# Emitting a key at its first occurrence in a group, with four tail columns and a landing wait for each

### What does this kernel compute?

```python
src, dst = src[argsort(dst)], dst[argsort(dst)]          # setup_inputs
edge_index = stack([src, dst])
h = relu(layernorm(x)); x = x + L0(h, edge_index)        # segment_sum(x[row] * norm, col), three times
h = relu(layernorm(x)); x = x + L1(h, edge_weight, ...)  # segment_sum(feat[src] * weight, dst)
h = relu(layernorm(x)); x = x + L2(h, edge_index, ...)   # segment_sum(w * x[src], dst), K = 3
h = relu(layernorm(x)); x = x + L3(h, src, dst, ...)     # exp scores, segment_sum over rows
```

### What was edited?

A key is emitted at its first occurrence in a group: column j is compared with columns 0 to j. TAIL is 4, and tail column i is compared only with columns 0 to i of the next group. Each tail column has a semaphore of its own: GpSimd issues column 0 when the six body columns of the group before have landed, and column i + 1 when tail column i has landed. SLOTS goes from 12 to 18. The diff, without the changes of names alone:

```diff
-TAIL = 2
-OWN_AT = [sum(G - i for i in range(j)) * P for j in range(G + 1)]
+TAIL = 4
+BODY = G - TAIL
+OWN_AT = [sum(range(1, j + 1)) * P for j in range(G + 1)]
...
-SLOTS = 12
+SLOTS = 18
...
-    equal_tail, is_row = take([P, 2, TAIL, GE], BF16), take([P, 2, G, P], BF16)
+    equal_tail, is_row = take([P, 2, OWN_AT[TAIL]], BF16), take([P, 2, G, P], BF16)
...
             def compare_tail(g, b):
                 for i in range(TAIL):
                     ins = nc.vector.scalar_tensor_tensor(
-                        equal_tail[:, b, i, :], key_row[b], keys[:, bass.ds(g * G - TAIL + i, 1)], all_mask,
-                        ALU.is_equal, ALU.mult, accum_out=later_tail[:, b, i:i + 1])
+                        equal_tail[:, b, OWN_AT[i]:OWN_AT[i + 1]], key_row[b][:, 0:(i + 1) * P],
+                        keys[:, bass.ds(g * G - TAIL + i, 1)], masks[:, 0:(i + 1) * P], ALU.is_equal, ALU.mult, accum_out=next_tail[:, b, i:i + 1])
...
             def compare_own(g, b, more=True):
                 for j in range(G):
                     ins = nc.vector.scalar_tensor_tensor(
-                        equal[b][:, OWN_AT[j]:OWN_AT[j + 1]], key_row[b][:, j * P:GE], keys[:, bass.ds(g * G + j, 1)],
-                        own_mask[:, 0:GE - j * P], ALU.is_equal, ALU.mult, accum_out=later[:, b, j:j + 1])
+                        equal[b][:, OWN_AT[j]:OWN_AT[j + 1]], key_row[b][:, 0:(j + 1) * P], keys[:, bass.ds(g * G + j, 1)],
+                        masks[:, GE - j * P:GE + P], ALU.is_equal, ALU.mult, accum_out=earlier[:, b, j:j + 1])
...
             def add_up(g, b, carry=True):
                 for m in range(G):
                     sums = totals[:, b, 8 * m:8 * m + 6]
-                    for j in range(m + 1):
-                        at = OWN_AT[j] + (m - j) * P
+                    for j in range(m, G):
+                        at = OWN_AT[j] + m * P
...
                 if carry:
                     pe.wait_ge(carry_ready, g)
-                    for m in range(G):
-                        for i in range(TAIL):
-                            ins = nc.tensor.matmul(totals[:, b, 8 * m:8 * m + 6], equal_tail[:, b, i, m * P:(m + 1) * P],
+                    for m in range(TAIL):
+                        for i in range(m, TAIL):
+                            at = OWN_AT[i] + m * P
+                            ins = nc.tensor.matmul(totals[:, b, 8 * m:8 * m + 6], equal_tail[:, b, at:at + P],
...
-            def previous_landed(g):
-                pool.wait_ge(tail_landed, 16 * TAIL * g)
-                pool.sem_inc(groups_landed, 1)
-                pool.sem_inc(slots_free, 1)
+            def beside_tail(g, slot, end):
+
+                pool.wait_ge(body_landed, 16 * BODY * g)
+                pool.sem_inc(column_free, 1)
+                scatter(slot, range(1), body_landed)
+                for i in range(TAIL):
+                    pool.wait_ge(tail_landed[i], 16 * g)
+                    if i == TAIL - 1:
+                        pool.sem_inc(groups_landed, 1)
+                        pool.sem_inc(slots_free, 1)
+                    pool.sem_inc(column_free, 1)
+                    scatter(slot, range(i + 1, min(i + 2, end)), body_landed)
+
+            def scatter_tail(slot):
+                for i in range(TAIL):
+                    scatter(slot, range(BODY + i, BODY + i + 1), tail_landed[i])
 
             def group(g, slot):
                 begin(g)
-                pool.wait_ge(body_landed, 16 * BODY * g)
-                pool.sem_inc(group_taken, 1)
-                scatter(slot, range(TAIL), body_landed)
-                previous_landed(g)
-                scatter(slot, range(TAIL, BODY), body_landed)
-                scatter(slot, range(BODY, G), tail_landed)
+                beside_tail(g, slot, G)
+                scatter(slot, range(TAIL + 1, BODY), body_landed)
+                scatter_tail(slot)
...
             begin(NG - 1)
-            pool.wait_ge(body_landed, 16 * BODY * (NG - 1))
-            pool.sem_inc(group_taken, 1)
-            scatter((NG - 2) % SLOTS, range(rest), body_landed)
-            previous_landed(NG - 1)
+            beside_tail(NG - 1, (NG - 2) % SLOTS, rest)
```

More of the change, by code:

```diff
@@ L213, in tables_and_products @@
     carried, carried_parts = take([P, TAIL, 2], F32), take([P, TAIL, 2, 3], BF16)
-    later, later_tail, last_rel = take([P, 2, G], F32), take([P, 2, TAIL], F32), take([P, G], F32)
+    earlier, next_tail, first_rel = take([P, 2, G], F32), take([P, 2, TAIL], F32), take([P, G], F32)
     ones_bf, zero_bf = take([P, P], BF16), take([1, P], BF16)
-    ones_f, not_before, rows_iota = take([P, P], F32), take([P, P], F32), take([P, P], F32)
+    ones_f, not_after, rows_iota = take([P, P], F32), take([P, P], F32), take([P, P], F32)
     tiles_iota, partition = take([P, T], F32), take([P, 1], F32)
@@ L254, in tables_and_products @@
     in_degrees = slice(8 * G, 8 * G + T)
-    own_mask, all_mask = masks[:, 0:GE], masks[:, P:P + GE]
+    ones_mask = masks[:, 0:GE]
     row_numbers, tile_numbers = numbers[:, 0:P], numbers[:, P:P + T]
@@ L271, in tables_and_products @@
     extremes_ready, extremes_turned = sem("extremes_ready"), sem("extremes_turned")
-    needs_ready, group_started, group_taken = sem("needs_ready"), sem("group_started"), sem("group_taken")
+    needs_ready, group_started, column_free = sem("needs_ready"), sem("group_started"), sem("column_free")
     row_ready, first_keys = sem("row_ready"), sem("first_keys")
@@ L276, in tables_and_products @@
     totals_ready, totals_free = sem("totals_ready"), sem("totals_free")
-    later_added, last_found = sem("later_added"), sem("last_found")
+    tail_added, first_found = sem("tail_added"), sem("first_found")
     cells_ready, carry_step, carry_ready = sem("cells_ready"), sem("carry_step"), sem("carry_ready")
-    body_landed, tail_landed = sem("body_landed"), sem("tail_landed")
+    body_landed, tail_landed = sem("body_landed"), [sem(f"tail_landed{i}") for i in range(TAIL)]
     groups_landed, slots_free = sem("groups_landed"), sem("slots_free")
@@ L695, in _ @@
             nc.vector.memset(zero_bf[:], 0.0).then_inc(small_cleared, 1)
-            nc.vector.memset(masks[:, P:P + GE], 1.0).then_inc(masks_set, 1)
+            nc.vector.memset(ones_mask, 1.0).then_inc(masks_set, 1)
             link(nc.vector.memset(parts[:], 0.0))
@@ L723, in _ @@
             dve.wait_ge(pool_step, 8)
-            nc.vector.tensor_copy(masks[:, 0:P], not_before[:]).then_inc(masks_set, 1)
+            nc.vector.tensor_copy(masks[:, GE:GE + P], not_after[:]).then_inc(masks_set, 1)
             nc.vector.tensor_copy(row_numbers, rows_iota[:]).then_inc(masks_set, 1)
@@ L798, in choose_cells @@
                                         ).then_inc(totals_free, 1)
-                tail = slice(G - TAIL, G)
+                tail = slice(BODY, G)
                 if not final:
@@ L802, in choose_cells @@
                     nc.vector.scalar_tensor_tensor(
-                        carried[:], later[:, b, tail].unsqueeze(2).to_broadcast([P, TAIL, 2]), 1.0,
+                        carried[:], earlier[:, b, tail].unsqueeze(2).to_broadcast([P, TAIL, 2]), 1.0,
                         sums_of[:, tail], ALU.is_equal, ALU.mult).then_inc(carry_step, 1)
@@ L806, in choose_cells @@
                     dve.wait_ge(carry_step, 5 * g + 1)
[L807 to L813, removed]
+                    nc.vector.tensor_tensor(earlier[:, b, tail], earlier[:, b, tail], next_tail[:, 1 - b], ALU.add
+                                            ).then_inc(tail_added, 1)
+                    dve.wait_ge(tail_added, g + 1)
+                nc.vector.scalar_tensor_tensor(first_rel[:], earlier[:, b], 1.0, keys_rel[:, b], ALU.is_equal, ALU.mult
+                                               ).then_inc(first_found, 1)
+                dve.wait_ge(first_found, g + 1)
+                nc.vector.tensor_tensor(cell[:, at].rearrange("p a j -> p (a j)"), first_rel[:], dummy[:], ALU.add).then_inc(cells_ready, 1)
                 if not final:
@@ L1330, in _ @@
                                     pattern=[[-1, P]], channel_multiplier=1).then_inc(pool_step, 1)
-            nc.gpsimd.affine_select(out=not_before[:], in_=ones_f[:], compare_op=ALU.is_ge, fill=0.0, base=0,
-                                    pattern=[[1, P]], channel_multiplier=-1).then_inc(pool_step, 1)
+            nc.gpsimd.affine_select(out=not_after[:], in_=ones_f[:], compare_op=ALU.is_ge, fill=0.0, base=0,
+                                    pattern=[[-1, P]], channel_multiplier=1).then_inc(pool_step, 1)
             nc.gpsimd.iota(rows_iota[:], pattern=[[1, P]], base=0, channel_multiplier=0,
@@ L1352, in scatter @@
                         in_=amount[:, slot, j, :], in_offset=None, compute_op=ALU.add).then_inc(landed, 16)
-            BODY = G - TAIL
             def begin(g):
@@ L1360, in begin @@
                 pool.wait_ge(tiles_zeroed, need)
-            def previous_landed(g):
```

(18 more changed lines are left out.)

### Where does the old version spend its time?

How to read it: one execution, slowest core, us unless ns; L and a number is a source line. 1 busy time by engine, 2 the same in 40 slices (tenths; PEclk the granted TensorE clock), 3 DMA queues, 4 the chain that set the end, 5 groups by cost and what they waited for, 6 DMA issues and landing times. The chain is left out here.

```text
span 2409.2 us, 41312 instructions
## 1 busy us (share of the span) xinstructions
PE 1355.0 (56%) x13050; PEld 753.4 (31%) x13050; DVE 1785.5 (74%) x3954; ACT 636.8 (26%) x1822; POOL 1563.3 (65%) x1191
## 2 busy tenths in 40 slices
PE   2332223322323332332232677599999979999998
PEld 2222222222222222222222222143344433333334
DVE  8999999999999999999999000132321358999996
ACT  0000000012231332322111111010000238888884
POOL 1778888888888888888888677500000037878884
PEclk6555555555555555555555788699999988999997
DMA  5566666646666656664553999999997865333331
GB/s 202 164 164 188 182 176 164 164 110 164 168 167 211 164 164 190 172 184 110 130 142 63 341 368 368 327 366 359 395 397 295 326 169 161 106 103 105 107 106 50
DMA packets 253737, 481.44 MB, mean 200 GB/s; under 512 B 130709, under 2 KB 140092, under 8 KB 243932
## 3 DMA queue, kind: packets, MB, share of 16 engines
q1 hardware_dynamic: 113180, 229.09, 27.8%
q10 hardware_dynamic: 26000, 245.78, 25.5%
q0 software_dynamic: 114480, 5.67, 12.2%
HBM read 312.54 MB, written 167.91 MB: 199 GB/s over the span
## 5 line engine op out<-in xcount | busy, mean ns | idle before, releaser
L1350 POOL DMA_INDIRECT table<-held x782 | 1216.5, 1556 | 333.1 <-issue 307.5
L772 DVE SCALAR_TENSOR_TENSOR resident<-banks,ring,resident 128x1280 bf16<-128x1280 f32 (+9 forms) x790 | 694.2, 945 | 0.3 <-DVE ring L758 0.3
L1136 PE MATMUL banks<-ident,held 128*128 128x128 f32 x790 | 189.2, 426 | 880.1 <-DVE held L784 879.1
L1136 PEld LDWEIGHTS banks<-ident,held 128*128 128x128 f32 x790 | 157.6, 225 | 887.5 <-DVE held L784 886.0
L1545 DVE TENSOR_TENSOR att<-att,banks_d 128x1024 f32<-128x1024 f32 (+1 forms) x350 | 364.9, 1084 | 38.3 <-POOL att L1610 30.3
L1610 POOL TENSOR_SCALAR att<-att 128x1024 f32<-128x1024 f32 (+1 forms) x350 | 320.3, 934 | 86.5 <-ACT att L1513 86.4
L536 ACT ACTIVATE held<-held 128x128 f32<-128x128 f32 x575 | 172.0, 302 | 764.5 <-DMA weights_dram<-held 732.9
L1288 PE MATMUL banks<-ring,scaled 128*64 128x512 f32 x1120 | 300.2, 630 | 64.7 <-DMA ring<-counts_dram 43.8
L1513 ACT ACTIVATE att<-banks_d 128x1024 f32<-128x1024 f32 (+1 forms) x350 | 302.3, 915 | 80.6 <-PE banks_d L1633 80.5
L1398 POOL DMA_DIRECT2D parts_dram<-scaled x7 | 5.5, 779 | 374.9 <-DVE scaled L984 374.5
L764 DVE SCALAR_TENSOR_TENSOR scaled<-banks,ring,resident 128x1280 bf16<-128x1280 f32 x156 | 235.7, 1548 | 16.8 <-PE banks L1136 13.6
(11 more groups left out here) (227 smaller groups left out, 1449.7 us busy)
## 6 DMA issues: line engine op xcount, KB each, us to landing
table<-acc ACTq DMA_DIRECT2D x100, 800.0 KB
held<-table ACTq DMA_DIRECT2D x24, 3200.0 KB
ring<-weights_dram SPq DMA_DIRECT2D x60, 1280.0 KB, 13.5
ring<-counts_dram SPq DMA_DIRECT2D x54, 1280.0 KB, 13.1
weights_dram<-held ACTq DMA_DIRECT2D x25, 1600.0 KB
counts_dram<-c_tile ACTq DMA_DIRECT2D x24, 1600.0 KB, 5.6
count<-counts_dram SPq DMA_DIRECT2D x150, 256.0 KB, 2.7
table<-held POOLq DMA_INDIRECT x782, 3.0
```

Of the source, the lines that this page charges most:

```text
L772: ins = nc.vector.scalar_tensor_tensor(equal[b][:, OWN_AT[j]:OWN_AT[j + 1]], key_row[b][:, j * P:GE], keys[:, bass.ds(g * G + j, 1)], own_ ...
L1136: ins = nc.tensor.transpose(key_row[b][:, j * P:(j + 1) * P], keys_now[:, b, j:j + 1].to_broadcast([P, P]), k["ident"][:])
L1350: nc.gpsimd.indirect_dma_start(out=table, out_offset=bass.IndirectOffsetOnAxis(ap=cell[:, slot, j:j + 1], axis=0), in_=amount[:, slot, j, ...
```

### How fast was the old version?

| | before |
|---|---|
| median of 3 runs | 2408.28 us (2406.88 to 2414.96) |
| profiled execution, span | 2409.2 us |
| scatters L1350 on GpSimd | 782, mean 1556 ns, 1216.5 us busy, 333.1 us idle before them |
| comparisons with the next group L764 on VectorE | 156, 235.7 us |
| comparisons in the group L772 on VectorE | 790, 694.2 us |
| last L772 starts | 1316.4 us |
| last L1350 starts | 1552.56 us |
| busy: TensorE, VectorE, GpSimd | 56%, 74%, 65% |

### What happened to the run time?

Run time went down by 0.77%.

| | before | after |
|---|---|---|
| median | 2410.64 us (2406.88 to 2414.96) | 2391.92 us (2388.29 to 2394.68) |
| ratio | | 0.9923, 95% interval 0.9908 to 0.9937 |
| span of the profiled execution | 2409.2 us | 2386.2 us |
| last comparison in a group starts on VectorE | 1316.4 us | 1235.8 us |
| last group ends on VectorE | about 1322 us | about 1243 us |

The change makes the kernel 0.6 to 0.9% faster, 18.7 us by the medians.

What follows compares the result with a forecast made beforehand. GpSimd's scatters were taken to set the pace: hidden landing waits give about 30 us, with small early stalls some 35, with less traffic for the last loads about 38, so 2370 us, range 2350 to 2392 us.

Steps and rivals of the forecast that it cites:

- What bounds the stage: While the edge tables are built, GpSimd sets the pace with 782 scatters, one every 1.86 us.
- VectorE saves 72 us: VectorE's tail comparisons take 2.18 us in place of 3.10 us: 0.92 us a group, 72 us in 78 groups.
- The first propagation then begins near 1250 us: TensorE's first propagation begins near 1250 us because VectorE saves 72 us; eighteen slots allow the lead.
- This start doesn't set the end: TensorE's earlier first propagation alone doesn't set the end; TensorE stands 15 us before going on at 1546.8 us with late tiles.
- Four tails hide all but 4 to 8 us of 36: In front of groups' first scatters, 7.4 us of tail scatters hide all but 4 to 8 of 36 us landing waits.
- The end moves by as much as the last scatter: TensorE's going on with the late tiles, then busy to the end, moves by the scatters' 35 us and a few more.
- 5 us from the early stalls and 3 us from less traffic: Small stalls before 1327 us raise the scatters' gain from 30 to 35 us; last loads meeting less traffic make about 38.
- The forecast's way to no gain: Streams starting 72 us sooner lengthen landings beyond 7.4 us; five waits stall 0.5 to 1 us in 17 groups: 2418 us.
- the term of 30 us: On GpSimd, hidden landing waits in front of groups' first scatters let the scatters end about 30 us sooner.

### Why the prediction had the direction right and the gain twice too large

The main cause of the measured gain: the kernel ends 865 us after the counts of table tile 23 are copied, that copy hangs on the landing of the 77th group of scatters (number 76), and four tail columns in place of two let GpSimd stand less in front of its groups. In the profiled executions the copy moved from 1543.18 to 1521.36 us, 21.8 of the 23.0 us by which the spans differ. With two tails put back and all else of the change kept, the copy came at 1534.82 us and the kernel took 2403.5 us, where the whole change takes 2391.9 and the kernel before 2410.6.

GpSimd's standing is the time that it stands still, beyond its usual gap of 0.30 us, until scatters have landed; streams are the loads of matrix tiles for the products. Forecast were 2370 us, a gain of 38 us on the 2408.3 us measured till then, in three terms: 30 us of standing hidden, 5 us of small stalls while the table is zeroed, 3 us from less traffic at the end. The measured time, 2391.9 us, lies at the upper edge of the range of 2350 to 2392 us, and the gain of 18.7 us is just under half of the forecast. Step by step:

- **What bounds the stage: right.** GpSimd's scatters, one in 1.86 us, set the pace of the table in all seven kernels that were measured. With the landing signal written six columns later the last scatter of group 76 fell back by 18.9 us and the load behind it by 4.0 more; the copy came 22.8 us later and the kernel took 2413.0 us.
- **VectorE saves 72 us: right, a little low.** It ended 79 us sooner, at 1243 us.
- **The first propagation then begins near 1250 us: wrong, and nearly free.** It began at 1293.7 us. The wait stands in VectorE's list:

```profile
DVE scale L899 <- ACT scale L575: 49.4, 1, 49.4
```

  ScalarE computes the square root of the degrees behind the split of a table tile in its program, and before the change VectorE waited only 0.35 us for it. With the root one tile sooner the first propagation began at 1249.7 us and the kernel took 2388.9 us, 3 us less.
- **This start doesn't set the end: right, with a margin that was thinner than it looked.** With VectorE held to a lead of twelve groups and not eighteen, the first propagation began at 1312.9 us, TensorE still stood 12.6 us before it went on with tile 23, and the time was 2392.8 us. With five tail columns and a start at 1315.2 us TensorE's early work held back the copy, and the time was 2400.4 us.
- **Four tails hide all but 4 to 8 us of 36: wrong, the step that failed.** 16.5 us were left. The forecast took each gap of the kernel before and drew 3.7 us from it, as if a landing took as long with a longer queue behind it. It held for some groups: the gap over the usual one went from 3.95 to 0.30 us in front of group 70, from 5.97 to nothing in front of group 77. But in front of groups 69, 72 and 73 it was 4.15, 3.41 and 4.39 us before and 4.40, 2.95 and 3.51 us after: there the cover was longer by 3.7 us, and the landing by 2.8 to 4.0 us. A new gap of 3.2 us came in front of group 65, as the streams now start while it is scattered. Five tails brought 14.5 us against 16.0 us with four tails and a like start of the streams (twelve slots). So a part of these waits doesn't shrink with more scatters in flight, as a fixed latency would.

  The gaps that are left come where ScalarE's transfers of a table tile meet the streams: loads are issued at 1330.56 and 1390.44 us, ahead of the gaps at 1348.30 and 1407.24 us, and a store at 1410.73 us, ahead of the one at 1429.35 us, while groups 71 and 74, beside streams alone, had no gap, and neither had groups 75 and 76, beside a load and a store with few streams. Why the two together hold a landing up stays open. A lack of room in the DMA engines is argued and not shown, and the share of their time doesn't tell the stretches apart: it is 1.09 of 16 engines' time (packets overlap) from 1330 to 1351 us, ahead of the gap of 4.40 us, and 1.13 from 1372 to 1390 us, where streams ran alone and nothing was lost. No run without the loads was made.
- **The end moves by as much as the last scatter: wrong by 7 us.** The last scatter came 26.4 us sooner, but tile 23, for which TensorE waits, has its last edges in group 76. Of 19.2 us of standing that were hidden, 7.1 us lay in front of groups 77 and 78, behind that point, and only 12.1 us counted. Together with the 7.3 us from before the streams and a landing that was 2.6 us shorter this is the 21.8 us (22.0 by these rounded terms).
- **5 us from the early stalls and 3 us from less traffic: right in size.** The stalls of groups 1 to 4 fell from 11.6 to 6.2 us, and the kernel was 7.3 us ahead when group 60 started. How much of that the tails give isn't shown: with two tails put back these stalls were 7.2 us. The load of tile 23 followed group 76 by 2.6 us less, with two tails too.
- **The forecast's way to no gain didn't come.** It had all five landing waits of a group stall beside streams that start sooner. After 1243 us only one of the waits for a single tail column stood, by 0.51 us; all the rest of the 16.5 us is in front of first scatters. Its price of 48 us (2418 less 2370) is near the low end of what its own terms give: five waits of 0.5 to 1 us in 17 groups are 42 to 85 us.

So the step that failed is the term of 30 us, which was 12.1 us: 7.1 us were hidden where they don't count, and some 11 us weren't hidden at all.

The Trainium skill, page "DMA: Bandwidth & Descriptors", section "Queues, rings and completion order", says that a DMA engine takes a packet from each queue that has work in turn. The landing of a scatter, in GpSimd's line before, goes the way that this would have it, as it doubles when the other queues are busy; from 150 to 1243 us

```profile
DMA to landing us min/median/max: 2.9/3.0/3.6
```

and from 1327 to 1555 us, beside the streams,

```profile
DMA to landing us min/median/max: 5.8/6.6/9.1
```

The answer for the kernel after, from 1245 to 1528 us, beside its streams:

```profile
DMA to landing us min/median/max: 2.9/6.6/9.7
```

With 3.0 us two tails (3.7 us) cover a landing, with 6.6 us they don't, which is why the standing starts with the streams. The usual landing is 6.6 us in both kernels, so the cover of 7.4 us is enough for most, and the gaps that are left belong to single long ones. The view's 9.7 us at the most is short of what the longest gap needs (the last body scatter of group 68 ended at 1336.2 us, group 69 started at 1348.3 us), so which transfer ended that wait isn't settled. No run here takes the queues apart.

### What carries over to other kernels?

A gap that a wait leaves in the trace is no fixed latency when the DMA engines are full: more work in flight covered a bit over half of it here (36 to 16.5 us), and the next step in the same direction nearly nothing (16.0 to 14.5 us). Look which transfers run beside each gap that is left: here it was a table tile's load or store together with the streams. Before pulling an end forward, name the one transfer that the next stage waits for and count only what lies ahead of it; here 7 of 19 us lay behind it. When a stage is pulled forward, look at who else comes late to it by its place in a program (a square root behind a tile split kept VectorE waiting for 49 us, though it cost 3 us of time at the most), and how much slack the work has that was hidden beside it.

### What did the runs show of the hardware?

- A semaphore increment that stands behind ten scatters in GpSimd's program was given before they had run: with the landing signal written six columns later (11 us of scatters), the load that it starts came 4 us later against the last scatter of the group before, when four of the ten had started.
- The moment of a tile load against the scatters matters even where the DMA engines are 0.60 busy (300 to 1200 us): with the loads 3.4 us later in the group, every second group from 28 to 56 lost 0.4 to 2.7 us, 16.5 us in all, some 4 us more went beside the streams, and the gain of the change was gone (2412.95 us). That the loads do it is read from their times beside the gaps, not from a run without loads; the stores of the tiles moved with them.
- In the kernel after, the landings that the view gives are 3.0 to 3.1 us beside a tile's load and store with few streams (1450 to 1497 us), 6.5 us beside streams alone (1372 to 1390 us) and 9.7 us beside a load and streams (1330 to 1351 us).
- The Trainium skill, page "DMA: Bandwidth & Descriptors", section "Anatomy of one DMA — SWDGE (gpsimd) path", gives some 2 us as the fixed time of a DMA issued from GpSimd. The adding scatters here land in 2.9 us at the least and 3.0 us in the middle without streams beside them; the measurement decides.
